# Cross-attention scores from split keys and queries, in three passes on half-height row tiles

**Trace summary.** How to read it: one execution, slowest core, us unless ns; L and a number is a source line. 1 busy time by engine, 2 the same in 40 slices (tenths; PEclk the granted TensorE clock), 3 DMA queues, 4 the chain that set the end, 5 groups by cost and what they waited for, 6 DMA issues and landing times.

```text
span 368.4 us, 5094 instructions
## 1 busy us (share of the span) xinstructions
PE 351.8 (95%) x1972; PEld 297.9 (81%) x1972; DVE 263.8 (72%) x388; ACT 193.1 (52%) x264; POOL 15.8 (4%) x35
## 2 busy tenths in 40 slices
PE   6999999999999999999999889889799999999995
PEld 5888777787777787778988669679699999999993
DVE  2888937332233237777549989877999999999994
ACT  4542314322222235663046859753778888787861
POOL 1300000000000100000200020020000000000000
PEclk9999999999999999999999999999999999999999
DMA  7995300300000110226735477927199999999200
GB/s 210 414 352 207 114 2 29 114 2 0 2 0 0 40 48 23 93 85 230 269 109 218 113 264 287 358 93 255 57 354 351 347 353 346 360 346 360 83 2 28
DMA packets 17768, 63.71 MB, mean 173 GB/s; under 512 B 2352, under 2 KB 2480, under 8 KB 15824
## 3 DMA queue, kind: packets, MB, share of 16 engines
q1 hardware_dynamic: 17056, 61.02, 46.6%
q0 software_dynamic: 688, 2.36, 2.1%
HBM read 63.11 MB, written 0.26 MB: 172 GB/s over the span
## 4 chain that ended last, share of the span: by engine, by line
PE 81%; DVE 13%; ACT 2%; DMA 1%; issue 1%; POOL 0%; POOLq 0%; SPq 0%; DVEq 0%
PE proj L996 11%; PE proj L998 11%; PE proj L997 11%; PE sps L1114 8%; PE pvp L1136 8%; PE pvp L1368 6%; DVE hl L608 4%; PE tps L1124 4%; PE sps L996 3%; PE sps L998 3%; PE sps L997 3%; PE pvp L1372 3%; DMA raw<-in_ctx 1%; PE tps L1359 1%; PE proj L1054 1%
## 5 line engine op out<-in xcount | busy, mean ns | idle before, releaser
L385 ACT ACTIVATE hl<-raw 128x2048 fp32r<-128x2048 f32 (+3 forms) x39 | 55.8, 1431 | 26.9 <-PE proj L998 18.9
L996 PE MATMUL proj<-hl 128*128 128x512 f32 x128 | 55.5, 434 | 2.1 <-DVE hl L679 2.1
L385 ACT ACTIVATE hl<-area 128x1408 fp32r<-128x1408 f32 (+1 forms) x39 | 54.0, 1414 | 4.4 <-PE tps L998 4.4
L998 PE MATMUL proj<-hl 128*128 128x512 f32 x128 | 51.1, 399 | 0.0
L997 PE MATMUL proj<-hl 128*128 128x512 f32 x128 | 50.8, 397 | 0.0
L432 ACT ACTIVATE area<-area,nmax 128x1024 f32<-128x1024 f32 x16 | 18.4, 1152 | 61.7 <-DVE nmax L729 61.7
L885 DVE TENSOR_TENSOR hl<-area,hl 128x1408 fp32r<-128x1408 f32 x26 | 42.1, 1617 | 1.1 <-ACT hl L385 1.1
L608 DVE TENSOR_TENSOR hl<-raw,hl 128x2048 fp32r<-128x2048 f32 (+1 forms) x19 | 40.2, 2116 | 2.1 <-ACT hl L385 2.1
L726 DVE CUSTOM_DVE_ANT_0 area<-sps,mask 128x1024 f32<-128x1024 f32 x16 | 19.6, 1224 | 24.2 <-PE sps L1114 23.9
L1136 PEld LDWEIGHTS pvp<-area 128*128 128x128 f32 x256 | 30.4, 192 | 2.1 <-ACT area L385 0.6
L996 PEld LDWEIGHTS proj<-hl 128*128 128x128 f32 x128 | 24.7, 193 | 9.0 <-DVE hl L679 2.4
(11 more groups left out here) (236 smaller groups left out, 660.1 us busy)
## 6 DMA issues: line engine op xcount, KB each, us to landing
area<-in_w1r SPq DMA_DIRECT2D x12, 704.0 KB, 6.7
area<-in_w3r SPq DMA_DIRECT2D x12, 704.0 KB, 8.0
area<-in_w2r SPq DMA_DIRECT2D x12, 512.0 KB, 4.3
raw<-in_wom SPq DMA_DIRECT2D x4, 1024.0 KB, 4.8
raw<-in_ctx SPq DMA_DIRECT2D x3, 1024.0 KB, 10.6
raw<-in_wqu SPq DMA_DIRECT2D x4, 768.0 KB, 4.3
raw<-in_w1r SPq DMA_DIRECT2D x4, 704.0 KB, 6.6
raw<-in_w3r SPq DMA_DIRECT2D x4, 704.0 KB, 8.0
```

The lines of the kernel that those rows point to most:

```text
L385: return nc.scalar.activation(o, i, ACT.Copy)
L996: nc.tensor.matmul(o, w[0], m[0], start=start, stop=False)
L998: return nc.tensor.matmul(o, w[0], m[1], start=False, stop=stop)
```

**Timings so far.**

| | us |
|---|---|
| time, median of 3 (lowest, highest) | 369.62 (369.56, 370.41) |
| profiled execution, its own time | 370.22 |
| span of its trace | 368.4 |
| TensorE matmul busy in the span | 351.8 (95%) |
| VectorE busy | 263.8 (72%) |
| ScalarE busy | 193.1 (52%) |
| GpSimd busy | 15.8 (4%) |
| share of TensorE in the chain that ended last | 81% |
| share of VectorE in that chain | 13% |

**Reference program.**

```python
q = _w8a8_linear(x, wq, bq).reshape(B, N, H, D).transpose(0, 2, 1, 3)
k = (cond @ wk.T + bk).reshape(B, L, H, D).transpose(0, 2, 1, 3)
v = (cond @ wv.T + bv).reshape(B, L, H, D).transpose(0, 2, 1, 3)
scores = jnp.einsum('bhnd,bhld->bhnl', q, k) * inv_sqrt_d + mask[:, None]
attn = jax.nn.softmax(scores, axis=-1)
o = jnp.einsum('bhnl,bhld->bhnd', attn, v)
o = o.transpose(0, 2, 1, 3).reshape(B, N, C)
return _w8a8_linear(o, wo, bo)
```

**Patch.** Keys and queries are kept as a rounded half and a remainder, as the other operands are. ScalarE writes the rounded half of a key part, VectorE the remainder, so `proj` comes free after both. A step of scores takes two pairs of heads and 512 keys: three products for each pair, each over the 64 rows of that pair alone, and the two pairs write different banks of `sps`. There are 16 steps of 6 matmuls. VectorE's masked maximum comes in halves of 512 keys (32 instead of 16), with the sign turned, and a small instruction joins the halves. Some of VectorE's work of the query and output projections (scaling the weights, copying `xqT`, the diagonal of scales) goes to ScalarE for the first projection, and the order of the parts and of the remaining work is written out anew. The remainder of `qd`'s fill and its eight copies become two ScalarE and two VectorE instructions.

```diff
+        k_hl = [[keys_a[:, KEYS * g:KEYS * (g + 1)] for g in range(4)],
+                [keys_a[:, 4 * KEYS:5 * KEYS], keys_b[:, 0:KEYS], keys_b[:, KEYS:2 * KEYS], hl[:, 8 * ITEM:8 * ITEM + KEYS]]]
+        q_block = nc.alloc_sbuf_tensor_at("q_block", [P, 2, 4 * B, P], F32R, offset=qd_at)
+        q_hl = [q_block[:, i, :, :] for i in range(2)]
...
-            def k_evac(n):
+            def k_hi(n):
                 _, c, g = parts[n]
                 act.wait_ge(proj_mm, n + 1)
-                nc.scalar.activation(kbuf[:, g, (c % 2) * CH:(c % 2 + 1) * CH], proj[n % 2][:, :], ACT.Identity,
+                nc.scalar.activation(k_hl[0][g][:, (c % 2) * CH:(c % 2 + 1) * CH], proj[n % 2][:, :], ACT.Identity,
                                      bias=bkT[:, g:g + 1]).then_inc(k_out, 1)
...
+            def k_low(n):
+
+                _, c, g = parts[n]
+                t = slice((c % 2) * CH, (c % 2 + 1) * CH)
+                v.wait_ge(k_out, k_before[n])
+                nc.vector.scalar_tensor_tensor(k_hl[1][g][:, t], proj[n % 2][:, :], bkT[:, g:g + 1], k_hl[0][g][:, t],
+                                               ALU.add, ALU.subtract).then_inc(k_lo, 1)
...
-            def reduce_pair(w):
-
-                v.wait_ge(s_mm, w + 1)
-                v.wait_ge((mask_in, mask1_in)[w // NPAIR], 32)
-                if w >= 3:
-                    v.wait_ge(t_mm, 2 * (w - 2))
-                nc.vector.tensor_tensor_reduce(sbuf[:, w % 3, :], sps[:, :], mask[:, :], 1.0, -3e38, ALU.add, ALU.max,
-                                               accum_out=nmax[:, w:w + 1]).then_inc(s_red, 1)
-                v.wait_ge(s_red, w + 1)
-                nc.vector.tensor_scalar(nmax[:, 16 + w:17 + w], nmax[:, w:w + 1], -1.0, None, ALU.mult).then_inc(nm_ready, 1)
+            def reduce_half(i, c):
+
+                v.wait_ge(s_mm, 2 * i + c + 1)
+                v.wait_ge((mask_in, mask1_in)[i // 4], 32)
+                for h2 in range(2):
+                    w = 2 * i + h2
+                    if w >= 3 and c == 0:
+                        v.wait_ge(t_mm, 2 * (w - 2))
+                    m = 16 + 4 * (i % 4) + 2 * c + h2
+                    nc.vector.tensor_tensor_reduce(sbuf[:, w % 3, CH * c:CH * (c + 1)], sps[:, CH * h2:CH * (h2 + 1)],
+                                                   mask[:, CH * c:CH * (c + 1)], -1.0, 3e38, ALU.add, ALU.min,
+                                                   accum_out=nmax[:, m:m + 1]).then_inc(s_red, 1)
...
+            for i in range(5, NPAIR):
+                reduce_half(i, 0)
+                pt_evac(2 * i - 2)
...
+                lo(2 + i)
+                reduce_half(i, 1)
+                joint_max(i)
+                pt_evac(2 * i - 1)
...
                     if parts[m][0] == "K":
-                        pe.wait_ge(k_out, k_before[m])
+                        pe.wait_ge(k_lo, k_before[m])
...
-            def scores(w):
-                b, u = w // NPAIR, w % NPAIR
-                if w:
-                    pe.wait_ge(s_red, w)
-                for c in range(2):
-                    last = nc.tensor.matmul(sps[:, CH * c:CH * (c + 1)], qdv[:, b, u, :], kbuf[:, u // 2, CH * c:CH * (c + 1)],
-                                            start=True, stop=True)
+            def scores(i, c):
+                b, g = i // 4, i % 4
+                n = 2 * i + c
+                if n:
+                    pe.wait_ge(s_red, 2 * n)
+                t = slice(CH * c, CH * (c + 1))
+                for j, (wi, mi) in enumerate(((0, 0), (1, 0), (0, 1))):
+                    for h2 in range(2):
+                        rr = slice(64 * h2, 64 * (h2 + 1))
+                        last = nc.tensor.matmul(sps[:, CH * h2:CH * (h2 + 1)], q_hl[wi][rr, B * g + b, :], k_hl[mi][g][rr, t],
+                                                start=j == 0, stop=j == 2)
                 last.then_inc(s_mm, 1)
...
+            for i in range(5, NPAIR):
+                scores(i, 0)
+                p_transposes(2 * i - 2)
+                values(2 * i - 3)
+                scores(i, 1)
+                p_transposes(2 * i - 1)
+                values(2 * i - 2)
```

More of the change, by code:

```diff
@@ L46, in sem @@
             return ctx.enter_context(nc.semaphore(name))
+        base = (nc.sbuf_base + 31) // 32 * 32
         raw = sb("raw", [P, RAW, ITEM])
@@ L51, in build @@
         hl = sb("hl", [P, 2 * (W13 + W2) * 2], F32R)
[L52 to L59, removed]
+        vbuf = [area[:, 5120 + 4096 * b:5120 + 4096 * (b + 1)].rearrange("p (t n) -> p t n", t=8) for b in range(B)]
+        sbuf = area[:, 13312:16384].rearrange("p (r k) -> p r k", r=3)
+        wq_raw = area[:, 13312:15360].rearrange("p (t n) -> p t n", t=4)
+        wo_raw = area[:, 15360:17408].rearrange("p (t n) -> p t n", t=4)
+        wq_int = area[:, 9216:10240].bitcast(BF16).rearrange("p (t n) -> p t n", t=4)
+        wo_int = area[:, 10240:11264].bitcast(BF16).rearrange("p (t n) -> p t n", t=4)
         EW = W13 + W2
@@ L90, in build @@
         qd = sb("qd", [P, 2048])
-        qdv = qd[:, :].rearrange("p (b j q) -> p b j q", b=B, j=NPAIR)
+        area_at = base + 4 * RAW * ITEM
+        x_at = area_at + 4 * (17408 + 2 * (W13 + W2) * 2)
+        yT_at = x_at + 4 * 4 * D
+        qd_at = yT_at + 4 * (4 * D + KEYS)
+        keys_a = nc.alloc_sbuf_tensor_at("keys_a", [P, 5120], F32R, offset=area_at)
+        keys_b = nc.alloc_sbuf_tensor_at("keys_b", [P, 2048], F32R, offset=yT_at)
+        k_hl = [[keys_a[:, KEYS * g:KEYS * (g + 1)] for g in range(4)],
+                [keys_a[:, 4 * KEYS:5 * KEYS], keys_b[:, 0:KEYS], keys_b[:, KEYS:2 * KEYS], hl[:, 8 * ITEM:8 * ITEM + KEYS]]]
+        q_block = nc.alloc_sbuf_tensor_at("q_block", [P, 2, 4 * B, P], F32R, offset=qd_at)
+        q_hl = [q_block[:, i, :, :] for i in range(2)]
         krT = qd[:, 0:1024].rearrange("p (j t) -> p j t", j=8)
@@ L95, in build @@
         wint = sb("wint", [P, 2048])
+        ptbuf = [area[:, 16384:17408], wint[:, 0:1024]]
         wqT = wint[:, 0:1024].bitcast(BF16).rearrange("p (k n) -> p k n", k=KT)
@@ L117, in build @@
         small = sb("small", [P, 64])
+        pick = [small[:, 40 + i:41 + i] for i in range(2)]
         rsum = sb("rsum", [P, 32])
@@ L162, in build @@
         hi_first, lo_first = sem("hi_first"), sem("lo_first")
+        rs_ready = sem("w_scales_ready")
         stats, vareps, rstd = sem("ln_stats"), sem("ln_var_eps"), sem("ln_rstd")
@@ L169, in build @@
         proj_mm, k_out, v_out = sem("proj_mm"), sem("k_out"), sem("v_out")
+        k_lo, q_hi, w_scaled, pick_set = sem("k_low_out"), sem("q_high"), sem("w_scaled"), sem("pick_set")
         s_mm, s_red, nm_ready, e_done = sem("scores_mm"), sem("scores_reduced"), sem("neg_max"), sem("exp_done")
@@ L219, in build @@
             parts += [("K", c, g) for g in range(4)] + [("V", c, t) for t in range(4)]
[L220 to L224, removed]
+        tail = "V20 V21 V22 V23 K20 V30 K30 V31 K21 K31 V32 V33 K22 K32 K23 K33"
+        parts += [(p[0], int(p[1]), int(p[2])) for p in tail.split()]
         k_before = [sum(p[0] == "K" for p in parts[:n + 1]) for n in range(len(parts))]
@@ L331, in _ @@
             inverse_deviation(0)
-            nc.gpsimd.memset(qd[:, :], 0.0).then_inc(consts, 1)
+            gp.wait_ge(rstd, 1)
+            for r in range(4):
+                for i in range(2):
+                    if r or i:
+                        gp.wait_ge(pick_set, 2 * r + i)
+                    nc.gpsimd.memset(small[XD * r:XD * (r + 1), 40 + i:41 + i], X_SCALE if r % 2 == i else 0.0).then_inc(pick_set, 1)
+            gp.wait_ge(pick_set, 8)
             nc.gpsimd.memset(cmask[:, :], 0.0).then_inc(consts, 1)
-            gp.wait_ge(consts, 8)
+            gp.wait_ge(consts, 7)
             gp.affine_select(out=cmask[:, :], in_=cmask[:, :], compare_op=ALU.is_ge, fill=NEG, base=0,
                              pattern=[[-1, P]], channel_multiplier=1).then_inc(consts, 1)
+            gp.wait_ge(consts, 8)
+            nc.gpsimd.memset(cmask[S:P, 0:S], NEG).then_inc(consts, 1)
             gp.wait_ge(consts, 9)
-            nc.gpsimd.memset(cmask[S:P, 0:S], NEG).then_inc(consts, 1)
-            gp.wait_ge(consts, 10)
             gp.wait_ge(q_ready, 1)
             gp.dma_start(bias_a[:, :], rows(a["bo"])).then_inc(bo_in, 16)
-            gp.wait_ge(s_red, NPAIR)
+            gp.wait_ge(s_red, 2 * NPAIR)
             gp.dma_start(mask[0:S, :], a["mask"][S:P, :]).then_inc(mask1_in, 16)
@@ L396, in hi, with scale_weights @@
                 copy(where[q][0][:, 0:w], raw[:, q % RAW, 0:w]).then_inc(hi_done, 1)
-            def k_evac(n):
+            def k_hi(n):
                 _, c, g = parts[n]
                 act.wait_ge(proj_mm, n + 1)
-                nc.scalar.activation(kbuf[:, g, (c % 2) * CH:(c % 2 + 1) * CH], proj[n % 2][:, :], ACT.Identity,
+                nc.scalar.activation(k_hl[0][g][:, (c % 2) * CH:(c % 2 + 1) * CH], proj[n % 2][:, :], ACT.Identity,
```

(298 more changed lines are left out.)

**Estimate beforehand.** TensorE was taken to bound the kernel where the change acts. From 369.6 us, 12 gained on scores and 2.5 given back made 360 us, with 353.5 to 366.5 in 8 of 10 cases.

**After the run.**

| | before | after |
|---|---|---|
| median, us (lowest, highest) | 369.59 (369.44, 370.41), 4 runs | 363.90 (362.83, 364.09), 4 runs |
| span of the profiled execution, us | 368.4 | 362.2 |
| TensorE busy, us | 351.8 | 341.8 |
| VectorE busy, us | 263.8 | 266.3 |
| ScalarE busy, us | 193.1 | 201.1 |

The account below looks back on a forecast made before the run.

Parts of the forecast that it names:

- side by side: Score steps: two pairs on different rows and banks run at once, 48 slots making 11.0 us instead of 22.1.
- The step of scores: Cross-attention scores: three slots plus 0.3 us per step at the array's ends; 16 us for 16 steps, 12 us gained.
- The strongest way to be slower: Scores: 96 half-height matmuls of 397 ns, neither parallel nor overlapping, make 38 us instead of 28; kernel 380 us.
- waits at the start: Early key parts: each comes free only after ScalarE and VectorE in turn; 1 us taken off the gain.
- the 1.5 us given back in the second batch: Second batch, two pairs: TensorE needs about 7.2 us, VectorE near 6.5, its split between two maxima; 1.5 us off the gain.
- the later stages start earlier unchanged: Stages behind the cross-attention: they only start earlier and are otherwise unchanged; no time added or taken off.

Follow-up runs that it names:

- pair after pair: Changed kernel with only the six score matmuls of a step reordered: three for the first pair of heads, then three for the second, instead of alternating; 364.54 us.

**Why the prediction was right, and which of its terms were off.**

The forecast was 360 us (353.5 to 366.5); 363.9 was measured. The direction and the mechanism were right, and the gain came out 3.8 us smaller than forecast (5.7 against 9.5).

The main cause of the outcome is that the two halves of the array's rows work at the same time. With both pairs of heads sent through the same 64 rows, and nothing else changed, a score step took 1.59 us instead of 0.90 and the kernel 371.8 us instead of 363.9, against 369.6 before: the whole gain was gone. The forecast held side by side for the likelier case, and it was the case.

The step of scores was forecast at three slots of 0.23 us plus 0.3 for filling and emptying the array, 1 us. It came to 0.90, and to about 1.08 with what the next instruction loses. Against the 1.72 to 1.78 of before, 16 steps save 11 us, where 12 were forecast. This term was about right.

The strongest way to be slower, 96 matmuls that neither run side by side nor overlap, did not come about. Even on one half of the rows they follow each other every 0.23 us.

1 us was taken off for waits at the start, as key parts now come free only after ScalarE and VectorE in turn. It was not lost, but the lead of 0.8 us that the trace shows there is luck. The first score step starts at 63.65 us behind two parts of the second batch, where before it started at 61.73 behind one, and a part is 12 times 0.23, 2.8 us. Among the first matmuls eight ran at half pace in this execution, against twelve before, which explains as much by itself. It is not the change's doing: in the trace of the kernel with VectorE's splits moved and the last wait filled, whose program is the same up to there, twelve ran at half pace again and the step started at 64.66 us, 0.1 us off the 61.73 plus 2.8.

The term that was mis-sized is the 1.5 us given back in the second batch. The forecast counted VectorE's load for two pairs, found it below TensorE's, and saw the weight split between the two half maxima, but priced it too low, and it stopped at the idle time. In the trace TensorE idled 4.2 us between 128 and 167 us, against 0.3 before. 1.2 of them were a wait that the forecast did not see: the first batch's attention output, which frees the bank of the values, stood behind a split of 2.28 us. Another 2.1 were the second half maximum and the exponential behind it, each twice late by half a microsecond behind the next splits. The last 1.0 was the attention output of the second batch ahead of the last product with the values. Then the granted clock, 1.00 from 14 us until shortly before there, was 0.85 in the stretch behind, and that stretch took 10.3 us instead of 9.0, where the forecast had "the later stages start earlier unchanged".

The sum by the traces: 11 saved on scores, 0.8 ahead at the start by luck, 3.9 lost to waits (4.2 less 0.3) and 1.3 to the clock make 6.6 us, and the spans differ by 6.2. Some 0.4 us is not placed. Without the luck it is 5.8 us, and the medians differ by 5.7; whether the untraced executions started alike is not shown.

3.45 of the 5.2 us of waits and clock were taken back on the chip. With four matmuls of ones in the last wait alone the kernel took 362.6 us and the stretch behind it 8.9 us at full clock. With VectorE's splits moved behind the second maximum and behind the attention output as well, it took 360.5 us, 2.2 less, and the idle time fell to 1.2 us. Moving the splits alone gave 362.0 us with runs from 360.0 to 364.2, too wide to be judged by itself. What the clock hangs on stays in part open: with the last wait left open it fell in three of four traces, with the wait filled in neither of two.

**What to carry to other kernels.**

Two matmuls of 64 rows each, on separate halves and separate banks, cost one slot; count a step in slots and add what the change of height costs at both ends, here 0.4 us; that short steps of this kind are better gathered than scattered follows from it, but was not run. When the bounding engine gets faster, look at what stands ahead of its next wait on the other engines, not at their load: VectorE was busy for 29 of 38.5 us and yet held TensorE up, by work for a later layer that could have gone behind. And look at the granted clock behind new idle time: the wait of 0.97 us cost once, and in three of four traces a slower stretch behind it cost again.

**What was not expected of the hardware.**

The order of the six half-height matmuls in the program does not decide which of them share a slot: in the order pair after pair two started together at 97.23 us, read as the program's first and fourth, 0.57 us ahead of the third (97.80 us), and the step was still 0.90 us.

The granted clock fell behind a stretch in which TensorE was busy for 34.33 of 38.54 us and had last stood for 0.97 us: 24 matmuls of ones took 4.40 us instead of 2.82. With four matmuls of ones in that wait they took 2.94. The Trainium skill, page "TensorE: Matmul & The Clock Gate", Part 1, tells of two levels of TensorE's clock, half and full, set by how busy it has been. The pace at the head of both kernels agrees: matmuls of 512 columns followed each other every 0.43 us, which is the pace of 1.2 GHz (512 columns in 0.43 us), and then every 0.23. The record of the clock does not always show it: between 9 and 12 us it reads 0.60 in the kernel after, but 1.00 in the kernel before, while the matmuls there are 0.43 us apart.
